# A relational graph layer: edge rows as two halves side by side, four banks of sums, one low-row operation for a portion

## The chip, the core and the metric

The kernel runs on one core of a Trainium2 chip. Its time is that of one launch in device microseconds. The engines work side by side: TensorE (PE, with its weight loads as PEld), VectorE (DVE), ScalarE (ACT), GpSimd (POOL) and SyncE (SP), and the DMA queues that they issue to.

## What is computed

The layer takes 12500 nodes of 256 features and 200000 edges, sorted by their destination. With `xn` the normalised features it adds three things to the nodes:

```python
msg = xn[src] * edge_weight                       # one row for each edge
h = segment_sum(msg, relation, dst) / max(count, 1)   # mean by (relation, dst), 8 relations
gnn = einsum('rnc,rco->no', h, weight) + xn @ root + bias
mix = linear_attention(xn)                        # 8 heads, elu(x) + 1 features
x1 = x + gnn + mix
out = x1 + top2_of_6_experts(layernorm(x1))       # router, three dense layers an expert
```

The inputs are float32, and the result is held to that precision: a float32 operand of a fast matmul is split into a rounded high half and the low half that is left, and a product is then made of the parts.

## The kernel before, in words

**First stage** (to about 560 us). Nodes are normalised and multiplied by the eight relations' weights; the products go to a table `y_tab` in HBM, one row of 256 for each pair of a node and a relation. A second table `etab` holds for each edge the row of `y_tab` that it needs, its destination, and a coefficient (its weight over the count of its segment). After that, the sum over relations and sources is a weighted sum of rows of `y_tab` for each destination.

**Second stage** (from about 750 us). The nodes are taken in 25 super-tiles of 512 (`SUPER`), each of four node tiles of 128, the last one of two. The edges of a node tile lie in 17 tiles of 128 edges (`RANGE`), cut into portions of 6, 6 and 5 (`SIZES`), so that a super-tile has 12 portions and 68 tiles. Portion p of super-tile n is written (n,p) below.

The path of one portion:

- GpSimd (`portion`, `rows`, L1183) issues one indirect DMA for each tile of edges: 128 rows of `y_tab` into a slot of `ring`. There are six slots, and a slot is free when the matmuls of the portion six before are done (`portion_used`).
- Portions 0 to 3 of a super-tile (`PLAIN = 4`, 23 tiles) go the plain way: VectorE makes `sel`, one 128 x 128 matrix for each tile with the coefficient where the edge's destination is the column (`weighted`, L1408), and TensorE multiplies it in float32 with the raw rows into `acc` (L1751).
- Portions 4 to 11 (45 tiles) go as halves: ScalarE scales each tile's rows by the coefficient and rounds them to `row_hi` (`high`, L1240); VectorE makes a one-hot matrix `hot_r` for the whole portion in one operation (`one_hot`, L1417), then for each tile the low half `row_lo` = row x coefficient - `row_hi` (`low_rows`, L1425); TensorE multiplies the one-hot with `row_hi` and with `row_lo`, two matmuls of 256 columns a tile (L1757).

The sums of a super-tile stand in `acc`, four node tiles of 256 columns, which fills two banks of PSUM; the six others (`bank`, `NBANK = 6`) are handed round among all other products in a fixed order (`loop_items`, `layout`, `give`).

**An iteration** i finishes super-tile i and prepares super-tile i + 1. TensorE's order: queries and the root product of the next, transposes of the normalised features, the router, then for the experts e = 0 to 5 `h2` of e, `h1` of e + 1, the next portions of the next super-tile (`aggregate`, `AHEAD_W3`), and `w3` of e; in e = 5 `close_sum` (L1766) adds the attention and ends the sums. ScalarE evicts every hidden product in two operations (L1253, L1254) and, behind those of expert e, does `high` for the portions that `SPLIT_AT` names. VectorE makes the low halves of hidden products (L1533), the one-hots and low rows, and adds the experts' results into `y` (L1575). Every engine works through its own list in order; nothing overtakes.

Super-tile 0 has no iteration before it. Its portions are worked off in a loop over the 12 portions in which the keys of the first 36 node tiles are also done (up to `LATER = 9`) and the experts' weights are split, three arrays of 3072 columns, by ScalarE (L1324) and VectorE (L1650).

## Time and profile before

The median of three runs is 3079.1 us (3070.5 to 3082.5). The profiled execution took 3079.47 us, its span from the first to the last instruction 3078.0 us, at a mean granted TensorE clock of 0.98.

| engine | busy us | share of the span | instructions |
| --- | --- | --- | --- |
| TensorE, matmuls | 2950.3 | 96% | 16709 |
| TensorE, weight loads | 2583.5 | 84% | 16710 |
| VectorE | 2193.5 | 71% | 5382 |
| ScalarE | 1790.1 | 58% | 3422 |
| GpSimd | 1712.7 | 56% | 1696 |

Busy time is what an engine's instructions take from start to end; matmuls overlap one another, so TensorE's share says more than its work. Register, branch, semaphore and DMA-issuing instructions are not counted, except for GpSimd's indirect DMAs, whose descriptors it makes itself. The chain of waits is followed back from the last instruction, at each step to what released it; "issue" is time in which an engine waited for nothing that the profile shows. Idle time of an engine that does not bound the kernel costs nothing.

### The profile page before, as it was taken

What the parts mean: (1) busy time and instruction counts of PE and PEld (TensorE: products, weight loads), DVE (VectorE), ACT (ScalarE), POOL (GpSimd) and SP (SyncE); (2) the same over time, 40 slices, a digit from 0 to 9 for tenths busy, and PEclk for the clock granted to TensorE, in tenths of its full rate; (3) what the DMA queues carried; (4) which work ended last, traced back from release to release, by engine and by line L of the source; (5) the groups of instructions that cost most, each with busy time, mean ns of one, the idle gap of its engine ahead of it and who ended that gap; (6) DMA issues with size and microseconds to landing.
All of it is one profiled execution on the core that took longest, in us unless ns stands there. A gap on an engine that the chain in (4) does not pass through costs nothing.

```text
span 3078.0 us, 47322 instructions
## 1 busy us (share of the span) xinstructions
PE 2950.3 (96%) x16709; PEld 2583.5 (84%) x16710; DVE 2193.5 (71%) x5382; ACT 1790.1 (58%) x3422; POOL 1712.7 (56%) x1696
## 2 busy tenths in 40 slices
PE   6999999988879999999999999999999999999998
PEld 5888888866669888888988888888888888888887
DVE  4479656422568888777887877788777777877775
ACT  4455555543346666665666666566656565665655
POOL 1000000001767777777777777777777777777750
PEclk9999999988989999999999999999999999999999
DMA  7676555645633344444434444343444444344430
GB/s 254 255 265 229 202 206 214 233 159 217 232 122 113 120 127 128 132 129 123 130 111 121 130 132 130 122 127 105 128 127 132 127 123 127 110 128 128 132 91 10
DMA packets 179903, 456.67 MB, mean 148 GB/s; under 512 B 46661, under 2 KB 104987, under 8 KB 159474
## 3 DMA queue, kind: packets, MB, share of 16 engines
q0 software_dynamic: 80352, 219.14, 24.1%
q1 hardware_dynamic: 97118, 232.64, 21.0%
q8 instruction: 133, 2.18, 0.3%
q10 hardware_dynamic: 2196, 1.86, 0.2%
q14 instruction: 104, 0.84, 0.1%
HBM read 296.03 MB, written 158.29 MB: 148 GB/s over the span
## 4 chain that ended last, share of the span: by engine, by line
POOL 40%; PE 19%; issue 13%; DVE 2%; ACT 1%; SPq 1%; DMA 0%; DVEq 0%; ACTq 0%; POOLq 0%
POOL ring L1183 40%; PE bank L1694 11%; PE acc L1751 3%; PE acc L1757 2%; PE acc L1766 1%; PE acc L1694 1%; ACT row_hi L1240 1%; DVE row_lo L1425 1%; DMA xk<-xt_tab 0%; DVE zv L1602 0%; PE bank L1856 0%; PE bank L1721 0%; SPq L1113 0%; PE bank L1740 0%; PE bank L1807 0%
## 5 line engine op out<-in xcount | busy, mean ns | idle before, releaser
L1183 POOL DMA_INDIRECT ring<-y_tab,tab x1666 | 1698.1, 1019 | 534.7 <-issue 504.5
L1253 ACT ACTIVATE h_hi<-bank,bias_t 128x512 fp32r<-128x512 f32 (+1 forms) x600 | 406.7, 678 | 283.4 <-PE bank L1694 252.6
L1533 DVE TENSOR_TENSOR h_lo<-bank,h_hi 128x512 fp32r<-128x512 f32 (+1 forms) x600 | 381.2, 673 | 226.1 <-ACT bank L1254 223.8
L803 PE MATMUL yb<-wr_hi,xhl 128*128 128x512 f32 x1568 | 513.6, 400 | 28.4 <-ACT yst L363 26.4
L1240 ACT ACTIVATE row_hi<-ring,tab 128x256 fp32r<-128x256 f32 x1091 | 452.9, 500 | 113.3 <-issue 103.1
L1425 DVE SCALAR_TENSOR_TENSOR row_lo<-ring,tab,row_hi 128x256 fp32r<-128x256 f32 x1091 | 447.9, 477 | 74.8 <-ACT row_hi L1240 74.8
L363 ACT ACTIVATE yst<-yb 128x512 f32<-128x512 f32 x392 | 230.1, 595 | 323.1 <-PE yb L803 277.7
L1254 ACT ACTIVATE bank<-bank,bias_t 128x512 f32<-128x512 f32 (+1 forms) x600 | 386.4, 644 | 0.0
L803 PEld LDWEIGHTS yb<-wr_hi,xhl 128*128 128x128 f32 x1568 | 297.5, 190 | 103.0 <-ACT yst L363 28.6
L1694 PE MATMUL bank<-ew_hi,h_hi 128*128 128x256 f32 x1176 | 346.2, 294 | 2.4 <-DVE h_lo L1533 1.9
L1694 PE MATMUL bank<-ew_lo,h_hi 128*128 128x256 f32 x1176 | 331.2, 282 | 0.0
L1694 PE MATMUL bank<-ew_hi,h_lo 128*128 128x256 f32 x1176 | 330.8, 281 | 0.0
L1757 PE MATMUL acc<-row_hi,hot_r 128*128 128x256 f32 x1091 | 281.9, 294 | 50.9 <-DVE row_lo L1425 50.8
L803 PE MATMUL yb<-wr_lo,xhl 128*128 128x512 f32 x784 | 312.4, 398 | 0.0
L1175 POOL IOTA base_t<- 128x98 f32 x1 | 0.2, 223 | 558.1 <-POOLq L108 558.1
L1757 PE MATMUL acc<-row_lo,hot_r 128*128 128x256 f32 x1091 | 277.1, 290 | 0.0
L1757 PEld LDWEIGHTS acc<-row_hi,hot_r 128*128 128x128 f32 x1091 | 215.7, 198 | 58.9 <-DVE row_lo L1425 55.0
L1751 PE MATMUL acc<-ring,sel 128*128 128x256 f32 x1150 | 264.4, 379 | 0.0
L1694 PE MATMUL bank<-h_hi,ew_hi 128*128 128x512 f32 (+1 forms) x600 | 237.3, 396 | 2.0 <-DVE h_lo L1533 2.0
L1751 PEld LDWEIGHTS acc<-ring,sel 128*128 128x128 f32 x1150 | 214.1, 190 | 28.5
L1694 PE MATMUL bank<-h_hi,ew_lo 128*128 128x512 f32 (+1 forms) x600 | 234.7, 391 | 0.0
L1694 PE MATMUL bank<-h_lo,ew_hi 128*128 128x512 f32 (+1 forms) x600 | 234.7, 391 | 0.0
(280 smaller groups left out, 5813.1 us busy)
## 6 DMA issues: line engine op xcount, KB each, us to landing
y_tab<-yst SPq DMA_DIRECT2D x97, 1024.0 KB, 3.9
ring<-y_tab,tab POOLq DMA_INDIRECT x1666, 2.8
xt_tab<-xhl SPq DMA_DIRECT2D x25, 1024.0 KB, 4.0
xc<-xt_tab SPq DMA_DIRECT2D x25, 1024.0 KB, 5.0
x<-x_tab SPq DMA_DIRECT2D x49, 256.0 KB, 3.0
xs<-in_x SPq DMA_DIRECT2D x24, 512.0 KB, 6.0
x_tab<-xs SPq DMA_DIRECT2D x24, 512.0 KB, 5.0
out<-y SPq DMA_DIRECT2D x24, 512.0 KB
```

The costliest lines, as they stand in the source:

```text
L363: act.activation(yst[:, h, 2 * b:2 * b + 2, :], yb[(YB * u + b) % 3][:, :].rearrange("p (r n) -> p r n", r=2), ACT.Copy).then_inc(y_ev, 1)
L803: last = pe.matmul(out_ap, a, b, start=(i == 0), stop=(i == len(parts) - 1))
L1183: pool.indirect_dma_start(out=out_ap, out_offset=None, in_=y_tab[:, :], in_offset=bass.IndirectOffsetOnAxis(ap=idx_ap, axis=0)).then_inc(s ...
L1240: last = act.activation(row_hi[:, p % BUFS, q, :], ring[:, p % SLOTS, q, :], ACT.Copy, scale=tab[:, n % 2, t, k, 2:3])
L1253: act.activation(dest[:, m, 0:W], b[:, 0:W], ACT.Relu, bias=bias)
L1254: act.activation(b[:, 0:W], b[:, 0:W], ACT.Relu, bias=bias).then_inc(h_set, 1)
L1425: last = dve.scalar_tensor_tensor(out=row_lo[:, p % SLOTS, q, :], in0=ring[:, p % SLOTS, q, :], scalar=tab[:, n % 2, t, k, 2:3], in1=row_h ...
L1533: gone(dve.tensor_tensor(lo_[:, m, 0:W], bank[plan[kind, (e, m)][0]][:, 0:W], hi[:, m, 0:W].bitcast(F32), ALU.subtract))
L1694: last = pe.matmul(out_ap, a, b, start=(begin and i == 0), stop=(not more and i == len(parts) - 1), skip_group_check=more)
L1751: last = pe.matmul(sums(t), sel[:, p % BUFS, q, :], ring[:, p % SLOTS, q, :], start=False, stop=False, skip_group_check=True)
L1757: last = pe.matmul(sums(t), hot_r[:, p % BUFS, q, :], half, start=False, stop=False, skip_group_check=True)
L1766: last = pe.matmul(sums(t), qf[:, k, t * NT:(t + 1) * NT], kw_sb[:, k, :], start=False, stop=(k == KC - 1), skip_group_check=True)
```

## The change

Every portion now goes as halves. ScalarE scales a portion's tiles in place in `ring`, one operation a tile, and then rounds the whole portion with one operation into `halves[..., 0, :]`; VectorE makes the low halves of the whole portion with one subtraction into `halves[..., 1, :]`. The halves of a tile lie side by side, so that TensorE takes one matmul of 512 columns a tile. `acc` then has 512 columns for each of four node tiles, four banks, and `bank` has four left; the two parts of a sum are added by VectorE when it is added to `x1`. The root product works the same way. `ring` has four slots in place of six, and a slot is free when the low halves are made (`lo_ready`); `halves` and `hot_r` have two places each, free when the matmuls are done. Where the portions are prepared and used in the iteration shifts by about one.

```diff
-SLOTS, BUFS = 6, 2
+SLOTS, BUFS = 4, 2
-PLAIN = 4
-AHEAD_W3 = {0: (3,), 1: (4,), 2: (5, 6), 3: (7, 8), 4: (9, 10), 5: (11,)}
-SPLIT_AT = {0: (4,), 1: (5, 6), 2: (7, 8), 3: (9, 10), 4: (11,)}
+AHEAD_W3 = {0: (2,), 1: (3, 4), 2: (5, 6), 3: (7, 8), 4: (9, 10), 5: (11,)}
+SPLIT_AT = {0: (3, 4), 1: (5, 6), 2: (7, 8), 3: (9, 10), 4: (11, PARTS), 5: (PARTS + 1,)}
...
+            halves = sbuf(pc, "halves", [P, BUFS, PT, 2, C], F32R)
-            acc = psum(pc, "acc", (P, SUB * C))
-            NBANK = 6
+            acc = psum(pc, "acc", (P, SUB * 2 * C))
+            NBANK = 4
...
                 def portion(n, p):
-                    pool.wait_ge(portion_used, portions_before(n, p) - SLOTS + 1)
+                    if nth_portion(n, p) >= SLOTS:
+                        pool.wait_ge(lo_ready, nth_portion(n, p) - SLOTS + 1)
...
                 def high(n, p):
                     for q, (t, k) in enumerate(tiles_of_portion(p)):
-                        last = act.activation(row_hi[:, p % BUFS, q, :], ring[:, p % SLOTS, q, :],
-                                              ACT.Copy, scale=tab[:, n % 2, t, k, 2:3])
-                    last.then_inc(hi_ready, 1)
+                        act.activation(ring[:, p % SLOTS, q, :], ring[:, p % SLOTS, q, :],
+                                       ACT.Copy, scale=tab[:, n % 2, t, k, 2:3])
+                    act.drain()
+                    act.activation(halves[:, p % BUFS, 0:size, 0, :], ring[:, p % SLOTS, 0:size, :], ACT.Copy).then_inc(hi_ready, 1)
...
                 def low_rows(n, p):
-                    for q, (t, k) in enumerate(tiles_of_portion(p)):
-                        last = dve.scalar_tensor_tensor(out=row_lo[:, p % SLOTS, q, :], in0=ring[:, p % SLOTS, q, :],
-                                                        scalar=tab[:, n % 2, t, k, 2:3],
-                                                        in1=row_hi[:, p % BUFS, q, :].bitcast(F32),
-                                                        op0=ALU.mult, op1=ALU.subtract)
-                    last.then_inc(lo_ready, 1)
+                    dve.tensor_tensor(halves[:, p % BUFS, 0:size, 1, :], ring[:, p % SLOTS, 0:size, :],
+                                      halves[:, p % BUFS, 0:size, 0, :].bitcast(F32), ALU.subtract).then_inc(lo_ready, 1)
...
-                        dve.tensor_tensor(x1[:, 2 * h:2 * h + 2, :], acc[:, 2 * h * C:2 * (h + 1) * C].rearrange("p (t c) -> p t c", t=2),
-                                          x1[:, 2 * h:2 * h + 2, :], ALU.add).then_inc(x1_done, 1)
+                        dve.tensor_tensor(x1[:, two, :], acc_parts[:, two, 0, :], x1[:, two, :], ALU.add)
+                        dve.drain()
+                        dve.tensor_tensor(x1[:, two, :], acc_parts[:, two, 1, :], x1[:, two, :], ALU.add).then_inc(x1_done, 1)
...
                 def root(i, plan):
-                        last = in_parts(sums(t), lambda k: xc[:, 0, k, nodes], lambda k: xc[:, 1, k, nodes],
-                                        lambda k: wqr_hi[:, 1, k, :], lambda k: wqr_lo[:, 1, k, :], more=True, begin=t % 2 == 0)
+                        for k in range(KC):
+                            pe.matmul(sums(t), xc[:, 0, k, nodes], wqr[:, :, 1, k, :], start=(k == 0), stop=False,
+                                      skip_group_check=True)
+                            last = pe.matmul(sums(t)[:, 0:C], xc[:, 1, k, nodes], wqr[:, 0, 1, k, :], start=False, stop=False,
+                                             skip_group_check=True)
...
                 def aggregate(n, p):
-                        for q, (t, k) in enumerate(tiles_of_portion(p)):
-                            for half in (row_hi[:, p % BUFS, q, :], row_lo[:, p % SLOTS, q, :]):
-                                last = pe.matmul(sums(t), hot_r[:, p % BUFS, q, :], half, start=False, stop=False,
-                                                 skip_group_check=True)
+                    for q, (t, k) in enumerate(tiles_of_portion(p)):
+                        last = pe.matmul(sums(t), hot_r[:, p % BUFS, q, :], halves[:, p % BUFS, q, :, :], start=False, stop=False,
+                                         skip_group_check=True)
```

VectorE's order within an expert e with two portions c0 and c1 of `SPLIT_AT` is now: low halves of the hidden products, one-hot of c0, low rows of c0, the two additions of `w3`, one-hot of c1, low rows of c1. In the loop of super-tile 0, `high` and `low_rows` now run for portions 0 to 3 as well.

## Rows read from the trace of the kernel before

**Rows 1.** The page's part 4, the chain that ended last, by line.

```profile
POOL ring L1183 40%; PE bank L1694 11%; PE acc L1751 3%; PE acc L1757 2%; PE acc L1766 1%; PE acc L1694 1%; ACT row_hi L1240 1%; DVE row_lo L1425 1%; DMA xk<-xt_tab 0%; DVE zv L1602 0%; PE bank L1856 0%; PE bank L1721 0%; SPq L1113 0%; PE bank L1740 0%; PE bank L1807 0%
```

**Rows 2.** Line L1183: durations min/median/max in ns; what it waited for, us, times.

```profile
L1183 POOL DMA_INDIRECT ring<-y_tab,tab x1666: 942/946/3720, 758.8 to 2982.3; - x186
...
  PE acc L1757: 20.9, 6
```

**Rows 3.** Groups, GpSimd, 1782.95 to 2414.04: count, busy us, mean ns, idle before.

```profile
L1183 POOL DMA_INDIRECT ring<-y_tab,tab x476 | 486.4, 1022 | 145.0 <-issue 144.7 <-PE acc L1751 0.3
```

**Rows 4.** Timeline, GpSimd, 860 to 880: start, us, instruction, idle before.

```profile
862.07 0.94 POOL L1183 DMA_INDIRECT ring<-y_tab,tab  x1 [7.23 <-PE acc L1757]
...
877.55 1.04 POOL L1183 DMA_INDIRECT ring<-y_tab,tab  x1 [8.29 <-PE acc L1757]
```

**Rows 5.** Timeline, GpSimd: the last gather of super-tile 23.

```profile
2939.24 1.07 POOL L1183 DMA_INDIRECT ring<-y_tab,tab  x1 [0.30 <-issue]
```

**Rows 6.** Timeline, 798 to 804: a wide VectorE operation and a gather.

```profile
798.89 3.35 DVE L1650 TENSOR_TENSOR ew_lo<-stage,ew_hi 128x3072 fp32r<-128x3072 f32 x1
...
799.57 3.49 POOL L1183 DMA_INDIRECT ring<-y_tab,tab  x1 [0.30 <-issue]
```

**Rows 7.** Timeline, 1841 to 1858: low rows, one-hots and gathers.

```profile
1843.90 2.45 DVE L1425 SCALAR_TENSOR_TENSOR row_lo<-ring,tab,row_hi 128x256 fp32r<-128x256 f32 x6
1844.16 1.04 POOL L1183 DMA_INDIRECT ring<-y_tab,tab  x1 [0.30 <-issue]
...
1851.43 1.82 DVE L1417 TENSOR_TENSOR hot_r<-iota_w,rel_w 128x768 fp32r<-128x768 f32 x2
1851.95 2.12 POOL L1183 DMA_INDIRECT ring<-y_tab,tab  x1 [0.30 <-issue]
```

**Rows 8.** The chain in order of time: start, us, what (pieces of TensorE).

```profile
1271.23 5.66 PE bank L1694 x24
1276.89 2.60 PE acc L1751 x12
...
1504.57 2.87 PE acc L1757 x24
```

**Rows 9.** Windows, one iteration: PE, PEld, DVE, ACT, POOL busy (count), clock, DMA.

```profile
1427.60:1514.26 86.66, 86.66 (x531) 77.97 (x531) 70.80 (x185) 55.76 (x107) 66.55 (x67) 1.00 0.43 128
```

**Rows 10.** Timeline, ScalarE, 1836 to 1851: two portions rounded.

```profile
1838.35 4.51 ACT L1240 ACTIVATE row_hi<-ring,tab 128x256 fp32r<-128x256 f32 x11
```

**Rows 11.** Groups by form, 750 to 910, ScalarE and VectorE: wide operations.

```profile
L1324 ACT ACTIVATE ew_hi<-stage 128x3072 fp32r<-128x3072 f32 x3 | 8.3, 2758 | 0.0
...
L1290 ACT ACTIVATE wqr_hi<-xn_c 128x1024 fp32r<-128x1024 f32 x1 | 1.1, 1061 | 14.6 <-DMA xn_c<-in_L_gnn_root 14.6
...
L1650 DVE TENSOR_TENSOR ew_lo<-stage,ew_hi 128x3072 fp32r<-128x3072 f32 x3 | 10.1, 3355 | 5.4 <-ACT ew_hi L1324 5.4
...
L1358 DVE TENSOR_TENSOR wqr_lo<-xn_c,wqr_hi 128x1024 fp32r<-128x1024 f32 x1 | 1.2, 1226 | 10.4 <-ACT wqr_hi L1290 10.4
```

**Rows 12.** Groups by form, all engines, 1782.95 to 2414.04.

```profile
L1240 ACT ACTIVATE row_hi<-ring,tab 128x256 fp32r<-128x256 f32 x315 | 130.9, 501 | 40.8 <-issue 38.6 <-PE acc L1757 1.9
...
L1253 ACT ACTIVATE h_hi<-bank,bias_t 128x512 fp32r<-128x512 f32 x168 | 115.2, 686 | 77.2 <-PE bank L1694 68.7
L1254 ACT ACTIVATE bank<-bank,bias_t 128x512 f32<-128x512 f32 x169 | 110.2, 652 | 0.0
...
L1408 DVE TENSOR_SCALAR sel<-iota_w,rel_w,tab 128x128 f32<-128x128 f32 x161 | 43.9, 358 | 17.8 <-PE acc L1751 17.8
L1417 DVE TENSOR_TENSOR hot_r<-iota_w,rel_w 128x768 fp32r<-128x768 f32 x35 | 32.7, 951 | 0.6
...
L1417 DVE TENSOR_TENSOR hot_r<-iota_w,rel_w 128x640 fp32r<-128x640 f32 x21 | 17.1, 816 | 0.0
```

**Rows 13.** Timeline, 1317 to 1323: a portion's last gather, then ScalarE's wait for its rows.

```profile
1317.60 1.04 POOL L1183 DMA_INDIRECT ring<-y_tab,tab  x1 [0.30 <-issue]
...
1320.55 2.51 ACT L1240 ACTIVATE row_hi<-ring,tab 128x256 fp32r<-128x256 f32 x6 [4.34 <-issue]
```

More of the change, by code:

```diff
@@ L1266, in iteration @@
                         hidden("h1", 0, m)
+                    if more:
+                        high(i + 1, 2)
                     act.wait_ge(d_ready, i + 1)
@@ L1279, in iteration @@
                             gone(act.activation(gate_t[:, 0:W], take(i, plan, "gt", 0)[0:GROWS, 0:W], ACT.Copy))
-                        for p in SPLIT_AT.get(e, ()) if more else ():
+                        for p in SPLIT_AT[e] if more else ():
                             high(i + 1, p)
@@ L1305, in _ @@
                             key_parts(SUB * p + j)
-                            if p > PLAIN and j == 1:
+                            if p and j == 1:
                                 high(0, p - 1)
@@ L1324, in _ @@
                         act.activation(w_hi[j][:, :, :, :], stage[j % 2][:, :, :, :], ACT.Copy).then_inc(w_hi_set, 1)
+                for p in range(BUFS):
+                    high(1, p)
                 for s in range(SUPER - 1):
@@ L1544, in iteration @@
                                                ft_hi[:, k, 0:W].bitcast(F32), ALU.subtract))
+                    if more:
+                        low_rows(i + 1, 1)
                     low("h1", 0)
@@ L1547, in iteration @@
                     if more:
-                        prepare(i + 1, 3)
+                        prepare(i + 1, 2)
                     for e in range(EXPERTS):
-                        coming = SPLIT_AT.get(e, ()) if more else ()
+                        coming = SPLIT_AT[e] if more else ()
                         low("h2", e)
@@ L1560, in iteration @@
                             attention(i, plan)
-                        for p in coming:
-                            one_hot(i + 1, p)
-                        if e == EXPERTS - 1 and i + 2 < SUPER:
-                            prepare(i + 2, 0)
-                            prepare(i + 2, 1)
+                        if coming:
+                            one_hot(i + 1, coming[0])
+                        if len(coming) == 2:
+                            low_rows(i + 1, coming[0])
                         if e == EXPERTS - 1 and more:
@@ L1579, in iteration @@
                             gone(last)
-                            if h == 0 and coming:
-                                low_rows(i + 1, coming[0])
                         if e == 1:
@@ L1628, in _ @@
                             if p and j == 0:
-                                (weighted if p - 1 < PLAIN else one_hot)(0, p - 1)
-                            if p > PLAIN and j == 2:
+                                one_hot(0, p - 1)
+                            if p and j == 2:
                                 low_rows(0, p - 1)
@@ L1746, in aggregate @@
                         return
-                    if p < PLAIN:
-                        pe.wait_ge(sel_ready, plain_before(n, p) + 1)
-                        pe.wait_ge(rows_in[p % SLOTS], 16 * gathers(n, p))
-                        for q, (t, k) in enumerate(tiles_of_portion(p)):
-                            last = pe.matmul(sums(t), sel[:, p % BUFS, q, :], ring[:, p % SLOTS, q, :], start=False, stop=False,
-                                             skip_group_check=True)
-                    else:
-                        pe.wait_ge(lo_ready, split_before(n, p) + 1)
-                        for q, (t, k) in enumerate(tiles_of_portion(p)):
-                            for half in (row_hi[:, p % BUFS, q, :], row_lo[:, p % SLOTS, q, :]):
-                                last = pe.matmul(sums(t), hot_r[:, p % BUFS, q, :], half, start=False, stop=False,
-                                                 skip_group_check=True)
+                    pe.wait_ge(lo_ready, nth_portion(n, p) + 1)
+                    for q, (t, k) in enumerate(tiles_of_portion(p)):
+                        last = pe.matmul(sums(t), hot_r[:, p % BUFS, q, :], halves[:, p % BUFS, q, :, :], start=False, stop=False,
+                                         skip_group_check=True)
                     last.then_inc(portion_used, 1)
@@ L1765, in close_sum @@
                         for k in range(KC):
-                            last = pe.matmul(sums(t), qf[:, k, t * NT:(t + 1) * NT], kw_sb[:, k, :],
+                            last = pe.matmul(sums(t)[:, 0:C], qf[:, k, t * NT:(t + 1) * NT], kw_sb[:, k, :],
                                              start=False, stop=(k == KC - 1), skip_group_check=True)
```

96 lines of the change are left out of this document (41 added, 55 removed).

## The prediction

> **What bounds the kernel now.** I read the chain of waits first, then the engine it names, then that engine's neighbours. TensorE is busy 96% of the span, which looks like the answer, but the chain that ended last has GpSimd's gathers on top with 40%, and TensorE's largest line with 11% [rows 1]. The gathers (L1183, one indirect DMA for each tile of 128 edges) are 1666 instructions of 0.946 us median, and over the whole run they waited only 20.9 us for the matmuls that free their ring [rows 2]. So GpSimd runs without a pause from about 880 us on. In seven super-tiles of the steady state 476 gathers take 486.4 us and the gaps between them 145.0 us, all but 0.3 of it GpSimd's own issue [rows 3]: (486.4 + 145.0)/476 = 1.327 us each, and 68 of them are 90.2 us, which is the period of an iteration. The gathers of super-tiles 1 to 23 (1564 of them) run from 862.1, where the first gets its ring slot, to 2940.3 [rows 4, 5]: 2078.2 us, 90.4 for a super-tile. Before that lies 862.1 us, behind it 137.7 us to the end of the span (3078.0).
>
> A gather alone needs 0.946 + 0.303 (the gap, 144.7/476) = 1.25 us, so 68 need 85.0. The other 5 us are gathers that took longer, and these stand against one sort of VectorE work. While the weights are split, one VectorE operation with both inputs in SBUF runs 3.35 us from 798.89, and the gather issued at 799.57 takes 3.49 us: it ends at 803.06, 0.82 us behind the operation's end [rows 6]. All three such operations do this. Two one-hots back to back (1851.43, 1.82 us) hold the gather of 1851.95 for 2.12 us, again until 0.82 us behind their end [rows 7]. A gather thus seems to need something 0.946 - 0.82 = 0.13 us after its start, which such an operation withholds until it ends. The six short low-row operations at 1843.90 hold the gather of 1844.16 only 0.09 us: it gets in between two of them [rows 7].
>
> The Trainium skill (SBUF — State Buffer, Who interferes with whom) says that a VectorE operation with two SBUF inputs contends with a GpSimd instruction that reads SBUF, but infers that a tensor_tensor does not stall the making of descriptors. The first half agrees with the trace; the 3.49 us beside the 3.35 us speak against the second half. By that inference the change would cost GpSimd nothing, which is rival A below.
>
> **The change, part by part, for one super-tile (12 portions, 68 tiles).**
>
> TensorE. A plain portion of six tiles takes 2.60 us in twelve passes, 0.433 a tile; twelve tiles as two halves take 2.87, 0.239 a tile; a 512-column matmul takes 5.66/24 = 0.236 [rows 8]. So 23 plain tiles win 23 x 0.197 = 4.5 us and 45 others nothing; the root product (24 matmuls of 256 columns become 8 of 512 and 8 of 256) is 2.87 before and 8 x 0.236 + 8 x 0.12 = 2.85 after. This 4.6 us lies beside the gathers and is worth nothing while they bound. Four banks for six: the first product of h1 of the next-but-one expert then waits until w3, four items before it, is emptied by VectorE, which now does the low rows of a portion first. It costs nothing if TensorE has spare time, and up to 2 us in each of five experts, 10 us, if it has none; I take 0, since an iteration in which TensorE never waits takes 86.7 us today [rows 9], 82 without the 4.6, of a period that comes out near 101.
>
> ScalarE. 45 operations of 256 columns, 4.51/11 = 0.41 us apart [rows 10], become 68, and 12 roundings are added: from 1024 columns in 1.061 and 3072 in 2.758 [rows 11], 0.83 ns a column, 1.49 for 1536 and 1.27 for 1280. That is 27.9 + 8 x 1.49 + 4 x 1.27 + 12 drains (no row shows one: between 0 and the 0.5 of one operation, 0.1 taken) = 46.1 us for 18.5. The rest of ScalarE's iteration is 24 evictions in two operations of 0.686 and 0.652 [rows 12], each overlapping the next by some 0.09 as the 0.501 and the 0.41 of the roundings show, 1.16 a pair and 27.8 in all, and about 8 for queries, features, tables and gates: 82 us in all. With some 8 us of waits at the turn of an iteration it could not go faster than about 90. That is hidden under 101, and would decide if the gathers did not slow down.
>
> VectorE. 45 low-row operations of 0.40 apart and 23 scaled one-hots (0.358 alone, 0.30 apart) with 8 one-hots of 0.95 or 0.82 [rows 12] go, 32 us; 12 one-hots (11) and 12 wide low-row operations come. Their length from the same kind of row, 1024 columns in 1.226 and 3072 in 3.355 [rows 11], 1.04 ns a column: 1.76 for 1536 and 1.49 for 1280, together 20. Two more additions into x1 make 1.4. VectorE's sum stays at 32.
>
> GpSimd, the term that decides. The wide operation has two SBUF inputs and no gaps. At 1.25 us a gather, one always falls into it; it is held until the end, between L - 1.25 and L, so L - 0.62 on average: 1.14 for six tiles, 0.87 for five: 8 x 1.14 + 4 x 0.87 = 12.6 us. The one-hots, 8 of 0.95 and 4 of 0.82, catch one only sometimes: 0.95 x 0.95/2.5 = 0.36 and 0.27, 4.0 together. Uniform phases thus give 16.6. Phases need not be uniform. Where ScalarE waits for rows, it starts 1.9 us behind the end of the portion's last gather [rows 13]: 1.9 + 2.5 + 1.5 + 0.15 = 6.0 us later the wide operation starts, the gathers' moments are 0.43 + 1.25 k, so the one at 6.68 is held 1.08 us; for five tiles the start is at 5.35, the moment at 5.43, the hold 1.4. Near the mean again. The ends: 8 x 0.51 + 4 x 0.24 = 5 us at best and 8 x 1.76 + 4 x 1.49 + 4 = 24 at worst. I take 16, so 68 x 1.25 + 16 = 101 us for a super-tile instead of 90.4.
>
> The ring of four. A slot is free once the low rows are made, not when the matmuls are done, but there are four for six. In steady state gather p + 4 starts three portions, some 26 us, behind the end of gather p. A portion's own way is 1.9 + 4.1 + 1.8 = 8 us; the longest are portion 1, whose low rows wait for the features, and 2, behind the logits, 20 to 24 us by the order of work. Cost 0, up to 3 us if I misjudge them; a gain only at the start, below.
>
> The first stage (super-tile 0 among the keys). There the consumers bound: the gathers of (1,0) and (1,1) waited 7.2 and 8.3 us for slots of (0,6) and (0,7) [rows 4]. Afterwards (1,0) needs the low rows of (0,8), made about 2 us behind 877.6 today. Four steps get a rounding that they did not have (4.1 us, part of it under waits for the products: 2 each), the others about 1 each: 12 us. So (1,0) starts near 892, between 880 and 905.
>
> The last stage. From the last gather of super-tile 23: 1.4 us more for the second additions and 1.6 for a rounding in the chain, 141 for 137.7.
>
> **Sum**, on the profiled execution: 892 + 1564 x 1.25 + 23 x 16 + 141 = 892 + 1955 + 368 + 141 = 3356 us of span; 1.5 us lie around the span (3079.5 against 3078.0), and the profiled time is 0.4 above the median of the runs (3079.1). Forecast 3357 us, 9% slower. Its own range is 3270 to 3440: 11 to 19 us of holds, 880 to 905 at the start.
>
> **Rivals.**
> A: the wide operation does not hold gathers, or falls between them, as its 5 us end has it. For it: the six short ones at 1843.90 cost 0.09 us. Against it: every 3.35 us operation held its gather to the end. Then ScalarE bounds at about 90 to 92, and only the start costs: 3079 + 30 + 3 + 23 x 1 = 3135. Chance 10%.
> B: the holds add to the order of work: one-hot and wide operation run back to back (2.7 us, 2.1 held) in most portions, and the ring of four stalls GpSimd 3 us at the turn of each iteration. For it: two adjacent one-hots held one gather through both. Against it: VectorE mostly waits for ScalarE between them. 85 + 24 + 3 = 112 a super-tile: 892 + 23 x 112 + 141 + 1.5 = 3610; half of it, 106, gives 3473. Chance 14%.
> C, the other side: one long operation for six is a gain. The 1091 short ones go, with the part of today's 5 us that they cause; if a wide one held no gather, only the one-hots' 2 to 4 us stayed, GpSimd came to 88 and ScalarE, TensorE's 4.6 us saved, kept up. 2.4 x 23 = 55 us won less 33 for start and end: 3057. It decides if holds are under 3 us a super-tile and ScalarE's waits under 6. Chance 4%.
>
> **Chances.** Forecast 72%, A 10%, B 14%, C 4%. The range 3230 to 3480 leaves out C, most of A and the upper half of B. About 0.5% is what a measurement of this kernel can tell from no change; faster than that 3%, within it 3%, slower 94%.
>
> **What would show it.** In the profile afterwards: gathers of 1.2 us mean instead of 1.02, with the long ones ending 0.82 us behind a wide low-row operation; TensorE waiting for low rows in every iteration and its busy share down to 85 to 88%; GpSimd's waits for slots only before 900 us; iterations of 98 to 104 us. The forecast is wrong if gathers stay at 1.02 us (A), if GpSimd waits for slots in every iteration (B), or if ScalarE's idle time is gone while GpSimd waits.

## The result, and the profile after

The kernel after takes 3255.5 us (median of eight runs, 3251.4 to 3258.6), the kernel before 3073.7 beside it: a ratio of 1.0585, with a 95% interval of 1.0569 to 1.0600. The forecast was 3357 with a range of 3230 to 3480. The range holds the time, but the likeliest case's own range, 3270 to 3440, misses it by 15 us, and the sum is 101 us too high.

The profiled execution took 3255.8 us. Its span and its shares, from the first part of the page:

```profile
span 3254.2 us, 43580 instructions
PE 2929.5 (90%) x14843; PEld 2446.2 (75%) x14844; DVE 2208.3 (68%) x4159; ACT 2406.9 (74%) x4291; POOL 1856.0 (57%) x1696
```

| engine | busy before | busy after | share before | share after |
| --- | --- | --- | --- | --- |
| TensorE, matmuls | 2950.3 | 2929.5 | 96% | 90% |
| TensorE, weight loads | 2583.5 | 2446.2 | 84% | 75% |
| VectorE | 2193.5 | 2208.3 | 71% | 68% |
| ScalarE | 1790.1 | 2406.9 | 58% | 74% |
| GpSimd | 1712.7 | 1856.0 | 56% | 57% |

The eye goes to ScalarE, 617 us more. The chain that ended last (its share of the span by engine, then the costliest groups of its line) goes elsewhere:

```profile
POOL 53%; issue 16%; PE 4%; ACT 2%; DVE 2%; ACTq 0%; DVEq 0%; SPq 0%; DMA 0%
...
L1173 POOL DMA_INDIRECT ring<-y_tab,tab x1666 | 1841.4, 1105 | 558.3 <-issue 505.1
```

It is the gathers, now L1173, with 53% where they had 40% [rows 1], and their own issue with 16%. One takes 1105 ns on average; the median is the one of before, 946, so the loss sits in the long ones [rows 2]. The line's own view (durations min/median/max, then what it waited for, us, times) and GpSimd's waits from 930 us on:

```profile
L1173 POOL DMA_INDIRECT ring<-y_tab,tab x1666: 942/946/4028, 760.1 to 3150.4; - x186
...
  DVE halves L1416: 44.7, 7
```

```profile
POOL ring L1173 <- issue: 480.5, 1577, 0.3
```

From 890 us on no gather waits for a slot: the issue time is 0.30 us ahead of each of 1577. Super-tiles 1 to 23 run between these two gathers of GpSimd's timeline (start, us, instruction, idle before), as in [rows 4, 5]:

```profile
896.44 0.94 POOL L1173 DMA_INDIRECT ring<-y_tab,tab  x1 [0.30 <-issue]
...
3102.10 1.49 POOL L1173 DMA_INDIRECT ring<-y_tab,tab  x1 [0.30 <-issue]
```

That is 3103.6 - 896.4 = 2207.1 us, 95.96 for a super-tile instead of 90.36: 23 x 5.6 = 129 of the 176 us that the span grew. The start gives 34 (896.4 for 862.1), the end 13 (150.6 for 137.7). Over seven super-tiles (1953.50 to 2622.80) the group of the gathers, as in [rows 3], and those of the two other engines (count, busy us, mean ns, idle before), as in [rows 12]:

```profile
L1173 POOL DMA_INDIRECT ring<-y_tab,tab x477 | 525.8, 1102 | 145.3 <-issue 145.3
L1233 ACT ACTIVATE ring<-ring,tab 128x256 f32<-128x256 f32 x474 | 198.4, 504 | 9.4 <-issue 8.3 <-DMA ring<-y_tab,tab 0.8
L1236 ACT ACTIVATE halves<-ring 128x1536 fp32r<-128x1536 f32 x56 | 83.3, 1487 | 4.4 <-issue 0.7
L1416 DVE TENSOR_TENSOR halves<-ring,halves 128x1536 fp32r<-128x1536 f32 x56 | 98.2, 1753 | 20.1 <-ACT halves L1236 20.0
L1416 DVE TENSOR_TENSOR halves<-ring,halves 128x1280 fp32r<-128x1280 f32 x28 | 41.8, 1493 | 59.8 <-ACT halves L1236 59.8
```

(525.8 + 145.3)/477 = 1.407 us a gather, 95.7 for 68. Over its shortest usual time of 0.946 a gather is held 0.156 us on average, 10.6 us in these super-tiles and 11.0 over all 23; before it was 0.076, 5.2 and 5.1. So the whole growth of the period is holds (a hold is what a gather takes beyond 0.946 us). What one looks like, in the timeline of 1950 to 1971:

```profile
1950.41 0.94 POOL L1173 DMA_INDIRECT ring<-y_tab,tab  x1 [0.30 <-issue]
1950.57 1.76 DVE L1416 TENSOR_TENSOR halves<-ring,halves 128x1536 fp32r<-128x1536 f32 x1 [2.53 <-ACT halves L1236]
1951.66 1.49 POOL L1173 DMA_INDIRECT ring<-y_tab,tab  x1 [0.30 <-issue]
...
1954.00 0.94 DVE L1407 TENSOR_TENSOR hot_r<-iota_w,rel_w 128x768 fp32r<-128x768 f32 x1
1954.69 1.07 POOL L1173 DMA_INDIRECT ring<-y_tab,tab  x1 [0.30 <-issue]
1954.86 1.75 DVE L1416 TENSOR_TENSOR halves<-ring,halves 128x1536 fp32r<-128x1536 f32 x1
1956.07 1.37 POOL L1173 DMA_INDIRECT ring<-y_tab,tab  x1 [0.30 <-issue]
...
1967.37 1.76 DVE L1416 TENSOR_TENSOR halves<-ring,halves 128x1536 fp32r<-128x1536 f32 x1 [0.79 <-ACT halves L1236]
1967.70 2.24 POOL L1173 DMA_INDIRECT ring<-y_tab,tab  x1 [0.31 <-issue]
```

The low rows of 1967.37 end at 1969.13; the gather of 1967.70 ends at 1969.94, 0.81 behind, held 1.3 us. The gather of 1950.41 started 0.16 ahead of an operation and is not held at all; the next one is, by 0.54. And the low rows of 1954.86 hold the gather of 1956.07 only 0.42: the one-hot right before them had held the gather of 1954.69 until 0.82 behind its own end, and so set the next one's start to 1.21 us into the wide operation.

### The profile page after: what moved, and what is told of

Same layout as the page of the kernel before. It is cut to its first block, busy times and chain, and to the rows that moved or that the text cites. A ratio compares the mean times of both kernels' runs of the same rounds, so it can differ in the third digit from the quotient of the medians.

```text
span 3254.2 us, 43580 instructions
## 1 busy us (share of the span) xinstructions
PE 2929.5 (90%) x14843; PEld 2446.2 (75%) x14844; DVE 2208.3 (68%) x4159; ACT 2406.9 (74%) x4291; POOL 1856.0 (57%) x1696
## 4 chain that ended last, share of the span: by engine, by line
POOL 53%; issue 16%; PE 4%; ACT 2%; DVE 2%; ACTq 0%; DVEq 0%; SPq 0%; DMA 0%
POOL ring L1173 53%; PE bank L1679 3%; ACT ring L1233 1%; ACT halves L1236 0%; PE acc L1737 0%; DVE halves L1416 0%; DVE zv L1587 0%; PE bank L1835 0%; ACTq L1235 0%; ACT ew_hi L1320 0%; DVE hot_r L1407 0%; ACT bank L1248 0%; ACT h_hi L1247 0%; PE acc L1746 0%; DMA xn_c<-in_L_gnn_root 0%
## 5 line engine op out<-in xcount | busy, mean ns | idle before, releaser
L1173 POOL DMA_INDIRECT ring<-y_tab,tab x1666 | 1841.4, 1105 | 558.3 <-issue 505.1
L1233 ACT ACTIVATE ring<-ring,tab 128x256 f32<-128x256 f32 x1666 | 697.3, 504 | 69.4 <-issue 49.1
L1416 DVE TENSOR_TENSOR halves<-ring,halves 128x1536 fp32r<-128x1536 f32 (+1 forms) x294 | 489.9, 1666 | 295.8 <-ACT halves L1236 295.7
L1520 DVE TENSOR_TENSOR h_lo<-bank,h_hi 128x512 fp32r<-128x512 f32 (+1 forms) x600 | 388.5, 675 | 189.7 <-ACT bank L1248 186.8
L1737 PE MATMUL acc<-halves,hot_r 128*128 128x512 f32 x1666 | 454.1, 418 | 29.9 <-DVE halves L1416 29.9
L1236 ACT ACTIVATE halves<-ring 128x1536 fp32r<-128x1536 f32 (+1 forms) x294 | 416.4, 1416 | 21.1 <-issue 1.4
L1737 PEld LDWEIGHTS acc<-halves,hot_r 128*128 128x128 f32 x1666 | 329.7, 201 | 106.2 <-DVE halves L1416 32.3
L1679 PE MATMUL bank<-h_hi,ew_hi 128*128 128x512 f32 (+1 forms) x600 | 253.3, 422 | 83.2 <-DVE y L1562 81.2
L1679 PE MATMUL bank<-ft_hi,ew_hi 128*128 128x512 f32 (+1 forms) x600 | 245.6, 409 | 59.8 <-DVE y L1562 59.8
L1407 DVE TENSOR_TENSOR hot_r<-iota_w,rel_w 128x768 fp32r<-128x768 f32 (+1 forms) x294 | 267.2, 909 | 18.9 <-PE acc L1737 16.4
L1679 PE MATMUL bank<-h_lo,ew_hi 128*128 128x512 f32 (+1 forms) x600 | 246.4, 411 | 0.0
```

What stands on the lines that cost most here:

```text
L1173: pool.indirect_dma_start(out=out_ap, out_offset=None, in_=y_tab[:, :], in_offset=bass.IndirectOffsetOnAxis(ap=idx_ap, axis=0)).then_inc(s ...
L1233: act.activation(ring[:, p % SLOTS, q, :], ring[:, p % SLOTS, q, :], ACT.Copy, scale=tab[:, n % 2, t, k, 2:3])
L1236: act.activation(halves[:, p % BUFS, 0:size, 0, :], ring[:, p % SLOTS, 0:size, :], ACT.Copy).then_inc(hi_ready, 1)
L1407: dve.tensor_tensor(hot_r[:, p % BUFS, 0:size, :], iota_w[:, :].unsqueeze(1).to_broadcast([P, size, NT]), rel_w[:, n % 2, t, k:k + size].u ...
L1416: dve.tensor_tensor(halves[:, p % BUFS, 0:size, 1, :], ring[:, p % SLOTS, 0:size, :], halves[:, p % BUFS, 0:size, 0, :].bitcast(F32), ALU. ...
L1520: gone(dve.tensor_tensor(lo_[:, m, 0:W], bank[plan[kind, (e, m)][0]][:, 0:W], hi[:, m, 0:W].bitcast(F32), ALU.subtract))
```

## The experiments

The theory that the prediction left: the gathers and their holds set the period (H). Its rivals: ScalarE's second pass over the rows, or the order of VectorE and TensorE with four banks, sets it and the holds only fill time that would be idle. The working quantities of all runs, from the gathers in the trace of each run's profiled execution (start: when the first gather of super-tile 1 starts; period: the 1564 gathers of super-tiles 1 to 23, divided by 23; holds: what they took over 0.946 us, by super-tile; waits: what is left of the period beyond 68 x 0.946 and 68 x 0.303 of issue; tail: from the end of super-tile 23's last gather to the end of the span). The ratio is that of all the executions of a run:

| kernel | ratio to before | start | period | holds | waits | tail |
| --- | --- | --- | --- | --- | --- | --- |
| before | 1 | 862.1 | 90.36 | 5.1 | 0.3 | 137.7 |
| after | 1.0585 | 896.4 | 95.96 | 11.0 | 0 | 150.6 |
| e1 low rows narrow | 1.0596 | 899.0 | 95.82 | 9.8 | 1.1 | 152.7 |
| e2 before, low rows wide | 1.0454 | 859.5 | 96.54 | 11.2 | 0.4 | 137.9 |
| e12 before, no inputs | 0.9795 | 858.4 | 87.12 | 1.9 | 0.3 | 150.6 |
| e3 after, no inputs | 1.0480 | 893.2 | 94.46 | 3.4 | 6.2 | 155.4 |
| e4 one ScalarE pass | 1.0490 | 881.1 | 95.52 | 10.5 | 0.1 | 143.6 |
| e9 e3 and e4 together | 1.0019 | 878.0 | 89.41 | 3.3 | 1.1 | 149.6 |
| e14 one pass, old low rows | 1.0396 | 880.4 | 94.03 | 6.8 | 2.3 | 153.8 |
| e7 e14, one-hot by tile | 1.0543 | 895.1 | 95.59 | 6.7 | 3.9 | 155.3 |
| e5 before, four slots | 1.0059 | 887.9 | 90.33 | 4.9 | 0.5 | 136.1 |
| e6 before, one-hot by tile | 0.9978 | 863.1 | 90.07 | 4.7 | 0.4 | 136.2 |
| e11 before, six plain portions | 1.0028 | 859.5 | 89.40 | 3.5 | 0.9 | 154.8 |
| e13 e11 and e6 together | 1.0009 | 859.2 | 89.69 | 3.4 | 1.4 | 155.1 |

### The wide operation alone: e2 and e12

In the kernel before, whose order, slots and banks stay, the low rows of portions 4 to 11 are made by one operation a portion. In e2 it is the wide subtraction (the coefficient is left out of the low half); in e12 it writes as many columns but reads nothing (the low halves are left out).

```diff
-                        last = dve.scalar_tensor_tensor(out=row_lo[:, p % SLOTS, q, :], in0=ring[:, p % SLOTS, q, :], ...
+                    dve.tensor_tensor(row_lo[:, p % SLOTS, 0:size, :], ring[:, p % SLOTS, 0:size, :],
+                                      row_hi[:, p % BUFS, 0:size, :].bitcast(F32), ALU.subtract)   # e2
+                    dve.memset(row_lo[:, p % SLOTS, 0:size, :].bitcast(F32), 0.0)                  # e12
```

> The kernel before with one part of the change alone: portions 4 to 11 get their low rows in one subtraction of 1536 or 1280 columns. The coefficient is left out of that low half, since a wide operation can't take one for each tile; ring of six, six banks and ScalarE's work stay as before. Theory H: 8 wide operations hold 0.7 us each, 5.6 a super-tile, in place of 2.4 by the short ones: 3.2 x 23 = 74 us more, about 3148 us. Rivals S and R: no change or a few us less, 3060 to 3075, as VectorE's operations get 0.7 us shorter a portion.

> The kernel before with the low halves of portions 4 to 11 set to zero by one wide memset each, which reads nothing (the low half of the rows is left out). Same place and almost the same width as the wide subtraction that cost 4.5% in e2. Theory H (two inputs in SBUF are what holds a gather, not the width): the holds of the short low-row operations, 2.4 us a super-tile, go; gathers 85 + 2.6 = 87.6, TensorE 86.7: 23 x 2.8 = 64 us less, about 3015. Rival W (any wide VectorE operation holds gathers): 3200 or more, as e2.

e2 measured 3218.3 us, 1.0454 [1.0430, 1.0478]; e12 3013.4, 0.9795 [0.9781, 0.9810]. The same stretch as [rows 3], gathers and low rows of e2:

```profile
L1183 POOL DMA_INDIRECT ring<-y_tab,tab x446 | 498.4, 1118 | 135.9 <-issue 134.7 <-PE acc L1754 1.2
L1425 DVE TENSOR_TENSOR row_lo<-ring,row_hi 128x1536 fp32r<-128x1536 f32 x35 | 61.3, 1753 | 63.8 <-ACT row_hi L1240 63.8
```

and of e12:

```profile
L1183 POOL DMA_INDIRECT ring<-y_tab,tab x496 | 481.5, 971 | 151.1 <-issue 145.0 <-PE acc L1753 4.0 <-PE acc L1747 2.1
L1425 DVE MEMSET row_lo<- 128x1536 f32 x36 | 48.2, 1338 | 9.7 <-issue 9.7
```

Eight wide subtractions in a super-tile take the mean gather from 1022 [rows 3] to 1118 ns and the period from 90.4 to 96.5, and nothing else was touched: this is the mechanism of the forecast by itself, and dearer than I expected, since in this kernel's order the holds came out at 1.1 us (six tiles) and 1.0 (five) an operation for the 0.7 that I had put down, while eight operations of the same width without inputs leave the gather at 971. The memset is a quarter shorter, but of 151 gathers that start inside one (up to 0.17 us before its end, here and below), none is held until 0.82 behind its end. So the time on the engine alone does not hold a gather; the two inputs make the difference between these runs.

Other rows tell more of which inputs do it. In the kernel after 114 gathers start inside the subtraction `h_lo` of L1520 (0.68 us, one input in PSUM, one in SBUF), and none is held. But the copy of `eq` from `rden` (one input, in SBUF) holds every gather that starts inside it, 6 of 6 in the kernel after and 24 of 24 in e7 (below), again until 0.82 behind its end; here in e7:

```profile
2010.06 0.70 DVE L1383 COPY eq<-rden 128x1024 f32<-128x1024 f32 x1
2010.34 1.23 POOL L1173 DMA_INDIRECT ring<-y_tab,tab  x1 [0.30 <-issue]
```

So two inputs in SBUF hold a gather in a wide operation, but they are not the only thing that does; why the copy with its one input holds, no run shows. There is one such copy in an iteration, so it costs little here.

The rule that the prediction weighed (the Trainium skill, SBUF — State Buffer, Who interferes with whom) had two halves. That a VectorE operation with two SBUF inputs contends with a GpSimd instruction that reads SBUF agrees with both kernels; the inference that a tensor_tensor does not stall the making of descriptors does not: 1118 against 971 ns, and the measurement decides.

With most of its holds gone (1.9 us are left), e12 shows the next floor of the kernel before: TensorE, 72% of its chain, at 87.1 us.

### Holds, ScalarE's second pass, and both: e1, e3, e4, e9

e1 cuts the wide subtraction of the kernel after into one of 256 columns for each tile. e3 writes zeros for the low half (left out). e4 takes away ScalarE's second pass: it scales and rounds in one operation (the low half is then made from rows without coefficient). e9 is e3 and e4 together.

```diff
-                    dve.tensor_tensor(halves[:, p % BUFS, 0:size, 1, :], ring[:, p % SLOTS, 0:size, :], ...
+                    for q in range(size):                                                     # e1
+                        last = dve.tensor_tensor(halves[:, p % BUFS, q, 1, :], ring[:, p % SLOTS, q, :],
+                                                 halves[:, p % BUFS, q, 0, :].bitcast(F32), ALU.subtract)
+                    dve.memset(halves[:, p % BUFS, 0:size, 1, :].bitcast(F32), 0.0)            # e3, e9
...
-                        act.activation(ring[:, p % SLOTS, q, :], ring[:, p % SLOTS, q, :], ...
-                    act.drain()
-                    act.activation(halves[:, p % BUFS, 0:size, 0, :], ring[:, p % SLOTS, 0:size, :], ACT.Copy)
+                        last = act.activation(halves[:, p % BUFS, q, 0, :], ring[:, p % SLOTS, q, :],
+                                              ACT.Copy, scale=tab[:, n % 2, t, k, 2:3])        # e4, e9
```

> The changed kernel with one part undone: the low rows of a portion in 6 or 5 subtractions of 256 columns instead of one of 1536 or 1280; ScalarE, ring and banks stay as changed. Theory H (a wide VectorE operation with both inputs in SBUF holds a gather until its end, and GpSimd bounds): the holds fall from 11.1 us a super-tile to about 5.7 (the short operations of the kernel before cost 0.20 for six and 0.47 for five, the one-hots stay at 1.9), so 23 x 5.4 = 124 us less, about 3130 us, gathers of 1.03 us mean. Rival S (ScalarE's added scaling and rounding sets the iteration): 3255 within 10. Rival R (the ring of four and the four banks do): 3255 within 10.

> The changed kernel with the low half set to zero by one wide memset, which reads nothing; everything else stays. Theory H: only the one-hots hold gathers, some 2 us a super-tile, so GpSimd could do 87; the time is then set by it or by the next engine. If ScalarE's floor is 90, as the prediction has it, 23 x 5.9 = 136 us less, 3120 us; if not, down to 3050. In both cases gathers of at most 0.98 us mean. Rivals S and R: 3255 within 10.

> The changed kernel with ScalarE relieved: each tile is scaled and rounded into the high half in one operation, and the rounding of the whole portion (17 us of ScalarE a super-tile) is left out. The low half is made from the unscaled rows by the same wide subtraction, so the coefficient is missing from it. Theory H: GpSimd bounds and ScalarE is hidden, so 3255 within 25 (the rows come earlier, and the holds may fall into other phases). Rival S: 17 us a super-tile less for ScalarE give 3255 - 23 x 6 = 3117 or less, where the gathers' 90 stops it. Rival R: 3255.

> The changed kernel with both suspects taken out: ScalarE scales and rounds each tile straight into the high half (no rounding of the whole portion), and the low half is a memset of zeros. H2: each alone gave 30 us; together the gathers fall to about 88 us a super-tile, 881 + 23 x 88 + 143 + 1.5 = 3050. Rival R2 (a third floor, the four banks or the turn of the iteration, lies at 94 too): 3190 to 3220.

e1: 3259.2 us, 1.0596 [1.0572, 1.0621], no gain. e3: 3224.7, 1.0480 [1.0458, 1.0503]. e4: 3225.4, 1.0490 [1.0464, 1.0517]. e9: 3085.4, 1.0019 [1.0005, 1.0032]. The chains by engine, e1, then e3, e4 and e9:

```profile
ACT 23%; DVE 22%; PE 20%; ACTq 5%; issue 4%; DVEq 3%; SPq 0%; DMA 0%
```

```profile
ACT 23%; PE 22%; DVE 14%; issue 9%; ACTq 5%; DVEq 4%; POOL 1%; DMA 0%; SPq 0%
```

```profile
POOL 53%; issue 16%; PE 4%; DVE 2%; ACT 1%; DVEq 0%; SPq 0%; DMA 0%; ACTq 0%
```

```profile
PE 54%; DVE 10%; issue 5%; ACT 3%; DVEq 2%; SPq 0%; DMA 0%; ACTq 0%
```

Taking the holds away (e3) wins 31 us, taking the second pass away (e4) wins 30, and both together win 170. That is the mark of two floors at nearly one height: gathers with holds at 95.5 to 96, and a round of ScalarE, VectorE and TensorE at 94.5 right under it. In e4 the gathers still bound, and the win is 15 us at the start, 7 in the tail and 0.4 in each of 23 periods. In e3 the gathers have let go and wait 6.2 us a super-tile for slots. H as the only floor falls; H as the upper of two stands. I had put e9 at 3050 if nothing else bound, and at 3190 to 3220 if the four banks or the turn of the iteration were a third floor near 94. It has the four banks, and its period is 89.41: with little work on the other engines they are no floor near 94.

Why the second floor lies at 94.5, from e3, 1856 to 2518, seven super-tiles: the busy time of each engine in this stretch, and ScalarE's own waits:

```profile
1856.00:2518.00 662.00, 609.15 (x3163) 511.61 (x3162) 466.04 (x940) 559.15 (x983) 471.25 (x475) 0.95 0.40 118
```

```profile
ACT gate_t L1275 <- PE bank L1801: 38.2, 7, 6.9
ACT h_hi L1247 <- PE bank L1678: 25.8, 27, 1.9
ACT rh_c L1258 <- PE bank L1678: 19.0, 7, 2.7
ACT std_c L1251 <- DVE mv_c L1496: 8.6, 7, 1.2
```

559.2/7 = 79.9 us busy and, with 2.9 and 0.3 for two smaller ones, 94.8/7 = 13.5 of waits: 5.5 for the gates' product, 3.7 for hidden products, 2.7 for the router's and 1.2 for the row statistics. The prediction had 82 and 8.

Two things keep 94.5 from being the exact floor of the kernel after. The memset of e3 is 0.4 us shorter than the subtraction, and it lies on e3's chain, so with the subtraction the round may take longer; it is no longer than 95.96, as no gather waits for a slot there. And the mean granted clock of TensorE over 1856 to 2518 is 0.95 of full speed in e3 and in the kernel after, 0.98 in the kernel before and 1.00 in e12, where TensorE is busy for all of it. How much of the round comes of the lower clock, no run separates.

e1 misses by 130 us for two reasons. The round at 94.5 is one. The other is that the holds did not go: 9.8 us a super-tile for 11.0. In the portions of six tiles, holds that begin in a run of narrow operations are small (0.09 us a run), but those that begin in the one-hot ahead of it come to 0.76 where they were 0.16. Only 0.43 of that ends with the one-hot; the rest are 23 gathers, one an iteration, that no gap between the narrow operations let through, 3.6 to 3.8 us long:

```profile
2011.74 0.95 DVE L1407 TENSOR_TENSOR hot_r<-iota_w,rel_w 128x768 fp32r<-128x768 f32 x1
2011.95 3.56 POOL L1173 DMA_INDIRECT ring<-y_tab,tab  x1 [0.30 <-issue]
...
2012.60 2.10 DVE L1417 TENSOR_TENSOR halves<-ring,halves 128x256 fp32r<-128x256 f32 x6
```

That gather ends at 2015.51, 0.81 behind the sixth subtraction. A gather that is held already thus did not get in between two of the short operations. In the portions of five, one-hots hold 0.29 for 0.16 and the runs 0.38. Over seven super-tiles of e1:

```profile
L1173 POOL DMA_INDIRECT ring<-y_tab,tab x477 | 522.0, 1094 | 148.4 <-issue 142.6 <-DVE halves L1417 5.8
```

### The old low rows in the new layout: e14, e7

e14 computes everything: ScalarE in one pass as in e4, the low half by one operation for each tile, row x coefficient - high half, as before the change; halves, banks and one-hots stay as after. e7 also makes the one-hots for each tile.

```diff
-                    dve.tensor_tensor(halves[:, p % BUFS, 0:size, 1, :], ring[:, p % SLOTS, 0:size, :], ...
+                        last = dve.scalar_tensor_tensor(out=halves[:, p % BUFS, q, 1, :], in0=ring[:, p % SLOTS, q, :],
+                                                        scalar=tab[:, n % 2, t, k, 2:3],
+                                                        in1=halves[:, p % BUFS, q, 0, :].bitcast(F32),
+                                                        op0=ALU.mult, op1=ALU.subtract)        # e7, e14
...
-                    dve.tensor_tensor(hot_r[:, p % BUFS, 0:size, :], ...
+                        dve.tensor_scalar(hot_r[:, p % BUFS, q, :], iota_w[:, :], rel_w[:, n % 2, t, k:k + 1],
+                                          None, ALU.is_equal)                                  # e7 only
```

> The changed kernel's layout (halves side by side, four banks of sums, one 512-column matmul a tile) with short operations as before: ScalarE scales and rounds each tile in one operation, VectorE makes each tile's low half from row x coefficient - high half, and each tile's one-hot by itself from one SBUF input. H2: holds of 2.5 us a super-tile, period 88, 3050 to 3070, a little faster than before. R2: 3190 to 3220.

> The kernel after, with its halves side by side, its four banks and its wide one-hots; ScalarE scales and rounds each tile in one operation into its high half, and VectorE forms each low half by one operation from the row, its coefficient and the high half, as before the change. The whole result is computed. If the layout of halves and banks costs nothing and the loss lies in the wide subtraction's holds and in ScalarE's second pass over the rows: holds of 6 to 7 us in a super-tile, gathers at about 91.5 us a super-tile, 885 + 23 x 91.5 + 145 = about 3135 us. If instead the order of VectorE, TensorE and ScalarE with four banks is itself slower than before: a period of 93 to 96 us with GpSimd waiting for slots, 3170 to 3250 us.

e7: 3247.5 us, 1.0543 [1.0521, 1.0564]. e14: 3199.1, 1.0396 [1.0375, 1.0417]; both far from what I hoped; e14 lies inside its rival's 3170 to 3250, and e7 above both of its figures. Chains by engine, e7 and e14:

```profile
DVE 41%; PE 25%; DVEq 4%; ACT 3%; issue 3%; SPq 0%; DMA 0%; ACTq 0%
```

```profile
PE 33%; DVE 29%; ACT 6%; DVEq 4%; issue 3%; SPq 0%; DMA 0%; ACTq 0%
```

With the holds at 6.8 us and ScalarE in one pass, the period is still 94.0, and VectorE is what the chain shows beside TensorE: 2391 us busy in e14 and 2474 in e7 against 2193 before. All 68 tiles as halves, made tile by tile, are more work for VectorE than 23 scaled one-hots and 45 low rows were. So this kernel meets a floor of its own at about the same height. The wide operation was what kept VectorE's sum flat, and it is what holds the gathers; neither way gains. How much of e14's 94.0 is VectorE's sum and how much the four banks (which alone let e9 do 89.4), no run separates.

### The ring of four, and ways to better the kernel before: e5, e6, e11, e13

```diff
-SLOTS, BUFS = 6, 2
+SLOTS, BUFS = 4, 2                                    # e5
...
-                    dve.tensor_tensor(hot_r[:, p % BUFS, 0:size, :], ...
+                        dve.tensor_scalar(hot_r[:, p % BUFS, q, :], iota_w[:, :], rel_w[:, n % 2, t, k:k + 1],
+                                          None, ALU.is_equal)     # e6, e13
...
-PLAIN = 4
+PLAIN = 6                                             # e11, e13, which skip the halves of portions 4 and 5
```

> The kernel before with a ring of four slots instead of six, nothing else. Theory H2 (in the changed kernel two things bound at almost the same period: gathers with their holds, 95.4 us, and the order of ScalarE, TensorE and VectorE, 94.5): four slots cost the start only, about two portions, 15 to 20 us, and little in the iterations: 3092 to 3105. Rival R (four slots starve or stall the gathers in each iteration): some 4 us an iteration, 3170 or more.

> The kernel before with each tile's one-hot made by itself (iota compared with a scalar, one SBUF input) instead of one operation with two SBUF inputs for a portion. H2: the 2 us of holds that the one-hots cause in a super-tile go, the gathers come to 88.3 us, TensorE's 86.7 is next: 23 x 2 = 46 us less, about 3030. If VectorE's longer one-hots (6 x 0.30 for 0.95) delay the low rows, 3050 to 3075. A rival by which holds are no cost: no change.

> The kernel before with 6 of 12 portions going the plain way instead of 4 (34 tiles in place of 23): a try at a faster one. H: 6 low-row runs and one-hots a super-tile instead of 8, holds of 3.7 us for 5.0, gathers 88.7; TensorE 86.7 + 11 x 0.19 = 88.8: the two even out, 23 x 1.5 = 35 us less, about 3043. If the plain portions' matmuls come later than TensorE's spare time: no gain, 3075 to 3090.

> The same with each tile's one-hot made by itself from one SBUF input, as in e6. There the holds moved from the one-hots to the low rows and only 0.2% was won; with 6 portions I expect the same small step beside e11: 3035 to 3045, gathers at 88.4, TensorE at 88.8 bounding. A rival in which the holds are a fixed sum that moves about: no difference from e11.

e5: 3097.6 us, 1.0059 [1.0041, 1.0077]: 26 us at the start of the profiled execution (3103.1 us, the longest of four), the period unchanged. e6: 3072.8, 0.9978 [0.9968, 0.9989], where I had hoped for 3030: the one-hots no longer hold, and the low rows hold instead, 0.50 us a run of six for 0.20 and a run of five as before, 0.49 (the gather's mean over seven super-tiles, 1007 ns, against 1022 [rows 3]):

```profile
L1183 POOL DMA_INDIRECT ring<-y_tab,tab x482 | 485.3, 1007 | 146.9 <-issue 145.6 <-PE acc L1757 1.2
```

e11: 3084.2, 1.0028 [1.0014, 1.0041], and e13: 3078.6, 1.0009 [1.0001, 1.0018]: fewer halves relieve GpSimd, but each plain tile costs TensorE 0.19 us more, and TensorE takes over with 72% of the chain. (The trace of e11 is of an execution of 3072.1 us, the second fastest of twelve; what makes most of the others some 12 us longer it does not show.) The kernel before stands 3 us a super-tile above TensorE's floor of e12, and no version that computes everything gained more than e6's 0.2%.

## Why the prediction was right, and where it was wrong

**What bounds.** The gathers, as forecast: no slot waits from 890 us on, one run of gathers from 896 to 3104, long ones ending 0.8 us behind a wide low-row operation. The rule that an operation with two SBUF inputs holds a gather until it ends was read from three operations ahead of the steady state [rows 6]; e2 against e12 shows it, and in the kernel after all 282 gathers that start inside a wide low-row operation are held to its end.

**The term that was mis-sized: the holds, 16 us a super-tile.** Measured 11.0. The operation's length was right (1.753 and 1.493 us for 1.76 and 1.49), its mean hold was not: 0.74 and 0.66 us where uniform phases gave 1.14 and 0.87, and 0.16 for a one-hot where they gave 0.36 and 0.27. Two things were off. First, the prediction let a gather be held if a moment 0.13 us after its start fell into the operation. In the trace of after, from 930 us on, the start decides: 42 gathers that started up to 0.13 us ahead of a wide low-row operation were held by nothing, 27 that started 0.01 to 0.07 behind its start by 1.56 to 1.61 us. A hold is then the operation's length less 0.13 less the gather's lateness, 1.753 - 0.13 - 0.62 = 1.00 on average over uniform phases, and 0.74 for five tiles. Second, phases are not uniform. That they need not be stands in the prediction, but its one worked example, a portion whose rows come late, came out near the mean, and I let that decide. The frequent case is another: 106 of 187 six-tile operations follow a one-hot without a gap, and 74 of them meet a gather that starts about 1.2 us into them, as at 1954.86 above: 0.82 + 0.30 = 1.12 behind the one-hot's end, which lies 0.08 behind the next operation's start. They hold it for the last 0.42 us only. But the same neighbourhood has the 27 longest holds as well, those of the gathers that start just behind the wide operation, so that the mean of the 106 is 0.73, no milder than the 0.76 of the 81 others, where most gathers start 0.9 to 1.1 us into the operation. The phases are late in both, and why in the 81, no run shows. Rival B had named this neighbourhood as what would make the holds worse, 2.1 us for one-hot and wide operation together; they come to 0.93 here. In the sum, 23 x (11.0 - 16) = -115 us; against it stand +4 at the start (896.4 for 892) and +10 in the tail (150.6 for 141), while 1564 x 1.25 held within 2: together -101 on the span, the whole error.

**ScalarE's floor, about 90.** Its own work was right: two portions of six take 3.99 us each in the trace of after (4.05 forecast), and e3's period less its waits is 94.5 - 13.5 = 81 us (82 forecast). The 8 us of waits at the turn were 13.5. So the floor lay at 94.5 or a little above, at most 1.5 us under what happened, and not 11 under what was forecast. Rival A, at 3135, was priced wrongly by that: the kernel after without the holds of its wide operations is e3, 3224.7. The forecast of a loss was therefore safer than its reasons made it, and in that part lucky: even a wide operation that held nothing would have cost about 4.8%.

**Four banks at nothing.** Nothing, while the gathers bound; but the wait is there. Two of TensorE's waits, of the kernel after over the whole run (us, times, longest):

```profile
PE bank L1679 <- DVE y L1562: 141.1, 72, 3.8
PE acc L1737 <- DVE halves L1416: 29.9, 10, 5.2
```

I had said that it would wait for the low rows in every iteration, and be down to 85 to 88%. It waits for low rows ten times in all, for banks that VectorE empties three times an iteration, 141/24 = 5.9 us (a wait that the kernel before does not have), and is at 90%. So a step that was costed at nothing takes more than the 4.6 us that TensorE was to win, hidden either way.

**The ring of four at nothing in the steady state, dear at the start.** e5 shows both halves: period 90.33 for 90.36, start 26 us later; its slots still come free only when the matmuls are done, so 26 is not the price in the kernel after. There the start came 34 us later where 30 were forecast; the second pass has 15 of them (e4, 12 forecast for the roundings), and the other 19 no run takes apart.

**The tail.** 13 us more, where 3 were forecast. e4 gives 7 of them back, so the second pass is dearer at the end than one rounding; the rest was not looked into.

**The signs named for afterwards.** Gathers of 1.105 us (1.2 named), super-tiles of 94.5 to 96.8 us from the second on, by their first gathers (98 to 104), slot waits as named; TensorE's wait as above.

## What to carry to other kernels

Before pricing what a shared resource costs the engine that bounds, place the next floor as exactly: here a second lay at most 1.5 us below the first, the kernel that eases both (e14) met one at 94.0, and an edit that takes one away wins only the distance to the next. Price a hold by the phases that the order of work makes, not by uniform ones: find what comes right before the holding operation, because a first hold sets the moment of the next, and here the same order made both the shortest holds and the longest. Undo two suspects one by one and together; 31, 30 and 170 us say more than any single run.

## What was not expected of the hardware

A hold moves. Where one kind of operation stopped holding gathers, another began: in the portions of six tiles, holds that begin in a one-hot went from 0.16 to 0.76 us when the wide low rows went (e1), and those of low rows from 0.20 to 0.50 a run when the wide one-hots went (e6). Replacing one holding operation took 1.2 and 0.4 us a super-tile out of the sum, where its own holds had been 8.7 and 2.1.

The start rule is sharp: between 0.02 us ahead of a wide operation's start (the nearest of the 42) and 0.01 behind it lies the difference between no hold and the longest one, 1.6 us of a 1.75 us operation.
